# Products a block ahead of aggregation, sums a block later, one-hot in one instruction and two buffers

## The edit

On TensorE the products of block b+1 (in layer 1 also the hidden units of b+2) and the turning of the edge features of a block further on come before the aggregation of block b. ScalarE gets the same lead. VectorE joins block b, writes the row numbers of block b+4, and only then adds the window of block b-1. The one-hot is built by one `tensor_tensor` in place of eight `tensor_scalar`, into one of two buffers; the copy `rel` is gone. The far windows and the gathers are as they were.

```diff
-        rel = sb("rel", [P, TILES])
-        onehot = sb("onehot", [P, TILES, WINDOW])
+        onehot = sb("onehot", [P, 2, TILES, WINDOW])
...
 # TensorE
-            def features1(b, u, s):
+            def hidden(b, u, s):
 
                 pe.wait_ge(eaT_ready, s + (RING + 1))
...
                     last.then_inc(h_made, 1)
+
+            def features1(b, u, s):
+
                 for h in range(2):
                     pe.wait_ge(hT_ready, b * 2 + (RING + h + 1))
                     pe.wait_ge(joined, s * 2 + (RING + h - 1))
...
-                window(onehot).then_inc(agg_made, 1)
+                window(onehot[:, u % 2]).then_inc(agg_made, 1)
...
+                def stage_of(t, u, n):
+
+                    v = u + n
+                    if isinstance(t, int) and t * RING + v >= BLOCKS:
+                        return
+                    s = t * RING + (v + layer * BLOCKS)
+                    if n == ahead + 1:
+                        turn_edges(v % RING, s, t + (layer * ROUNDS + v // RING), F)
+                    else:
+                        stages[ahead - n](t * RING + v, v % RING, s)
...
                 def one_round(t):
                     rounds.load(t)
                     for u in range(RING):
-                        final = isinstance(t, int)
                         s = t * RING + (u + layer * BLOCKS)
+                        for n in range(1, ahead + 2):
+                            stage_of(t, u, n)
                         aggregate(u, s, *rounds.reach(u), messages_ready)
-
-                        if not (final and u == RING - 1):
-                            features(t * RING + (u + 1), (u + 1) % RING, s + 1)
-                        if not (final and u >= RING - 2):
-                            turn_edges((u + 2) % RING, s + 2, t + (layer * ROUNDS + (u + 2) // RING), F)
...
-            edges(1, F1, features1, lambda s, h: pe.wait_ge(joined, s * 2 + (RING + h + 1)))
+            edges(1, F1, (hidden, features1), lambda s, h: pe.wait_ge(joined, s * 2 + (RING + h + 1)))
...
 # ScalarE, for each u of a round: a due chunk's stage comes first, then
+                        v = u + ahead
+                        if not (final and v >= RING):
+                            turned(t * RING + v, v % RING, t * RING + (v + layer * BLOCKS))
+                        v = u + ahead - 1
+                        if not (final and v >= RING):
+                            post(t * RING + v, v % RING, t * RING + (v + layer * BLOCKS))
...
-            edges(0, block0, {2: lambda c, n: hidden0(n)})
+            edges(0, 1, turned0, messages0, {2: lambda c, n: hidden0(n)})
...
-            edges(1, block1, {1: lambda c, n: input1(n), 2: lambda c, n: hidden1(n), 3: lambda c, n: deviations1(c)})
+            edges(1, 3, turned1, hidden_units, {1: lambda c, n: input1(n), 2: lambda c, n: hidden1(n), 3: lambda c, n: deviations1(c)})
...
 # VectorE
+                def finish(b, s, lo, hi):
+
+                    dve.wait_ge(rel_set, s + (RING + 1))
...
+                    dve.wait_ge(agg_made, s + (RING + 1))
+                    add_window(lo).then_inc(agg_added, 1)
+                    dve.wait_ge(agg_added, s + (RING + 1))
+                    dve.sem_inc(dve_waited, 1)
...
-                        nc.vector.tensor_copy(rel[:, :], rel_all[:, ds(b * TILES, TILES)]).then_inc(rel_set, 1)
-                        nc.vector.tensor_copy(rel_far[:, :], rel_all[:, ds(b * TILES, TILES)]).then_inc(rel_set, 1)
-                        dve.wait_ge(rel_set, s * 2 + (RING + 2))
-                        build_onehot(onehot, rel).then_inc(onehot_ready, 1)
...
+                        before = not (first and u == 0)
+                        if before:
+                            nc.vector.tensor_copy(rel_far[:, :], rel_of(b - 1)).then_inc(rel_set, 1)
+                        nc.vector.tensor_tensor(onehot[:, u % 2], iota_row[:, :].unsqueeze(1).to_broadcast([P, TILES, WINDOW]),
+                                                rel_of(b).unsqueeze(2).to_broadcast([P, TILES, WINDOW]),
+                                                ALU.is_equal).then_inc(onehot_ready, 1)
+                        join(t, u, s)
+                        nc.vector.tensor_copy(idx[:, u, :], src_all[:, ds((b + RING) * TILES, TILES)]).then_inc(idx_ready, 1)
+                        if before:
+                            if u == 0:
+                                lo, hi = (dve.snap(r, min_val=0, max_val=N - 1) for r in (last_lo, last_hi))
+                            else:
+                                lo, hi = rounds.reach(u - 1)
+                            finish(b - 1, s - 1, lo, hi)
+                        if u in stages or u == RING - 1:
                             with dve.If(rounds.due() >= rounds.next_chunk() + 1):
...
+                nc.vector.tensor_copy(rel_far[:, :], rel_of(BLOCKS - 1)).then_inc(rel_set, 1)
+                finish(BLOCKS - 1, (layer + 1) * BLOCKS - 1, *rounds.reach(RING - 1))
```

More of the change, by code:

```diff
@@ L614, in aggregate @@
                         pe.wait_ge(far_onehot, rounds.next_far())
-                        window(onehot_far).then_inc(far_made, 1)
+                        window(onehot_far[:, :, :]).then_inc(far_made, 1)
                     pe.wait_ge(far_added, pe.snap(rounds.far, min_val=1))
@@ L649, in chunk_last, with edges @@
                     last.then_inc(ck_out_made, 1)
-            def edges(layer, F, features, messages_ready):
+            def edges(layer, F, stages, messages_ready):
                 rounds.start_layer()
-                turn_edges(0, layer * BLOCKS, layer * ROUNDS, F)
-                features(0, 0, layer * BLOCKS)
-                turn_edges(1, layer * BLOCKS + 1, layer * ROUNDS, F)
+                ahead = len(stages)
+                def stage_of(t, u, n):
[7 more added lines that the diff above has]
+                        stages[ahead - n](t * RING + v, v % RING, s)
+                for v in range(ahead + 1):
+                    for n in range(1, ahead + 2):
+                        if v - ahead - 1 + n >= 0:
+                            stage_of(0, v - ahead - 1, n)
                 def one_round(t):
@@ L690, in edges @@
                         chunk_last(layer, n)
-            edges(0, F0, features0, lambda s, h: pe.wait_ge(msg_ready, s * 2 + (RING + h + 1)))
+            edges(0, F0, (features0,), lambda s, h: pe.wait_ge(msg_ready, s * 2 + (RING + h + 1)))
             def turn_back(c, u):
@@ L746, in deviations1, with edges, one_round @@
                 nc.scalar.activation(ck_lnsd[:, :], ck_lnmv[:, :, 1], ACT.Sqrt, bias=eps_c[0:PN, :]).then_inc(ck_lnsd_ready, 1)
-            def edges(layer, one_block, stages):
+            def edges(layer, ahead, turned, post, stages):
                 rounds.start_layer()
-                with act.Fori(0, ROUNDS) as t:
+                for v in range(ahead):
+                    turned(v, v, v + layer * BLOCKS)
+                    if v < ahead - 1:
+                        post(v, v, v + layer * BLOCKS)
+                def one_round(t):
+                    final = isinstance(t, int)
                     rounds.load(t, META_DUE)
                     for u in range(RING):
-                        one_block(t * RING + u, u, t * RING + (u + layer * BLOCKS))
                         if u in stages:
@@ L760, in edges @@
                                     rounds.chunk_done()
+                        v = u + ahead
[4 more added lines that the diff above has]
+                            post(t * RING + v, v % RING, t * RING + (v + layer * BLOCKS))
+                with act.Fori(0, ROUNDS - 1) as t:
+                    one_round(t)
+                one_round(ROUNDS - 1)
                 with act.If(rounds.next_chunk() < CHUNKS):
@@ L764, in edges, with turned0, messages0 @@
                             stages[u](c, c + layer * CHUNKS)
-            def block0(b, u, s):
+            def turned0(b, u, s):
                 edge_features(u, s, HALF * F0, feat_made, s * 2 + (RING - 2))
+            def messages0(b, u, s):
                 for h in range(2):
@@ L771, in block0, with turned1, hidden_units @@
                     nc.scalar.activation(half, half, ACT.Relu).then_inc(msg_ready, 1)
-            def block1(b, u, s):
+            def turned1(b, u, s):
                 edge_features(u, s, HALF * F1, h_made, b * 2 + (RING - 2))
+            def hidden_units(b, u, s):
                 for h in range(2):
@@ L942, in normalized1, with edges, rel_of, build_far_onehot @@
                 last.then_inc(ck_yn_ready, 1)
-            def edges(layer, op, early, late):
+            last_lo, last_hi = dve.alloc_register("dve_last_lo"), dve.alloc_register("dve_last_hi")
+            def edges(layer, op, stages):
                 agg = (aggA, aggB)[layer]
                 rounds.start_layer()
-                def build_onehot(to, of):
+                def rel_of(b):
+                    return rel_all[:, ds(b * TILES, TILES)]
+                def build_far_onehot():
```

(59 more changed lines are left out.)

## The computation

```python
def _L0_gnn_ref(x, edge_index, edge_attr, We, be, W1, b1, W2, b2, gamma, beta):
    src = edge_index[0]
    dst = edge_index[1]
    msg = jax.nn.relu(x[src] + edge_attr @ We + be)
    aggr = jax.ops.segment_sum(msg, dst, num_segments=x.shape[0])
    h = x + aggr
    h = jax.nn.relu(h @ W1 + b1) @ W2 + b2
    ...  # batch norm over the nodes
    return jax.nn.relu(h)

def _L1_gnn_ref(x, edge_index, edge_attr, W1, b1, W2, b2, Ws, bs, Wn, bn):
    src, dst = (edge_index[0], edge_index[1])
    h = jax.nn.relu(edge_attr @ W1.T + b1)
    w = h @ W2.T + b2
    msg = w * x[src]
    agg = jax.ops.segment_sum(msg, dst, num_segments=x.shape[0])
    return jax.nn.relu(x @ Ws.T + bs + agg @ Wn.T + bn)

x = _layernorm(x + _L0_gnn_ref(x, ..., edge_attr_32, ...), axis=-1)
x = _layernorm(x + _L1_gnn_ref(x, ..., edge_attr_17, ...), axis=-1)
```

## Baseline

| what | value |
|---|---|
| time, median of 3 runs | 4021.58 us (4021.51 to 4022.65) |
| span of the profiled execution | 4019.5 us |
| POOL busy | 2998.7 us (75%) |
| PE busy | 2862.9 us (71%) |
| PEld busy | 2384.5 us (59%) |
| DVE busy | 1529.4 us (38%) |
| ACT busy | 729.7 us (18%) |
| chain that ended last | POOL 70%, issue 25%, all else 1% or less each |
| DMA, mean | 55 GB/s |

### One profiled run, no edit

One profiled execution on the slowest core, in us unless ns is written; L12 is line 12 of the kernel. 1 busy time (PEld: TensorE's weight loads), 2 busy tenths in 40 slices (PEclk: granted clock), 3 DMA queues, 4 the chain that ended last, 5 costly groups with the idle time before them and its releaser, 6 DMA issues.

```text
span 4019.5 us, 59570 instructions
## 1 busy us (share of the span) xinstructions
PE 2862.9 (71%) x15146; PEld 2384.5 (59%) x15147; DVE 1529.4 (38%) x6281; ACT 729.7 (18%) x1357; POOL 2998.7 (75%) x3227
## 2 busy tenths in 40 slices
PE   4656565666555655666578888887888888888787
PEld 3434443444444444444368877777777877888777
DVE  4333333333333333333443343333333333343333
ACT  3111111111111111111331111121112112211211
POOL 7777777777777777777567777777777777777776
PEclk9777767776777677777656667777777677666776
DMA  3222222222222222222232222222222222222221
GB/s 76 54 55 56 55 54 55 56 55 54 55 57 54 55 54 57 54 56 54 74 83 53 50 50 54 50 50 52 51 51 50 52 52 50 50 52 52 52 52 41
DMA packets 178094, 219.83 MB, mean 55 GB/s; under 512 B 61707, under 2 KB 127508, under 8 KB 178076
## 3 DMA queue, kind: packets, MB, share of 16 engines
q0 software_dynamic: 100352, 154.34, 19.1%
q1 hardware_dynamic: 77724, 65.27, 5.7%
HBM read 209.77 MB, written 9.60 MB: 55 GB/s over the span
## 4 chain that ended last, share of the span: by engine, by line
POOL 70%; issue 25%; PE 1%; DVE 1%; DMA 1%; POOLq 1%; ACT 1%; DVEq 0%; ACTq 0%; SPq 0%
POOL g L500 70%; DMA g<-in_x_dram,idx 1%; PE bank L609 1%; ACT shared L794 0%; POOLq L498 0%; POOLq L493 0%; PE bank L701 0%; POOLq L496 0%; DVE g L977 0%; ACT g L771 0%; DMA g<-x_rows,idx 0%; DMA shared<-in_src_dram 0%; DVE lnmv L1039 0%; ACT shared_f L807 0%; DVE reach L841 0%
## 5 line engine op out<-in xcount | busy, mean ns | idle before, releaser
L500 POOL DMA_INDIRECT g<-x_rows,idx x1568 | 1482.4, 945 | 480.8 <-issue 478.9
L500 POOL DMA_INDIRECT g<-in_x_dram,idx x1568 | 1482.1, 945 | 478.7 <-issue 475.6
L609 PE MATMUL bank<-onehot,g 128*96 128x96 f32 x6272 | 985.3, 324 | 1077.8 <-ACT g L771 766.2
L609 PEld LDWEIGHTS bank<-onehot,g 128*96 128x96 f32 x6272 | 867.9, 228 | 1245.3 <-ACT g L771 863.3
L977 DVE TENSOR_TENSOR g<-bank,g 128x384 f32<-128x384 f32 x784 | 432.0, 553 | 1342.9 <-DMA g<-in_x_dram,idx 621.1
L952 DVE TENSOR_SCALAR onehot<-iota_row,rel 128x96 f32<-128x96 f32 x3136 | 624.1, 291 | 14.1
L598 PE MATMUL bank<-V_s,hT 97*128 97x96 f32 x3136 | 549.1, 349 | 7.7
L590 PE MATMUL bank<-eaT,V_pad 68*96 68x128 f32 x3136 | 549.6, 350 | 0.5 <-ACT eaT L726 0.5
L598 PEld LDWEIGHTS bank<-V_s,hT 97*128 97x128 f32 x3136 | 530.6, 263 | 28.1 <-issue 27.9
L581 PE MATMUL bank<-We_diag,eaT 128*128 128x384 f32 x784 | 520.0, 762 | 0.0
L590 PEld LDWEIGHTS bank<-eaT,V_pad 68*96 68x96 f32 x3136 | 518.6, 226 | 1.1 <-ACT eaT L726 1.0
(11 more groups left out here) (95 smaller groups left out, 850.2 us busy)
## 6 DMA issues: line engine op xcount, KB each, us to landing
g<-in_x_dram,idx POOLq DMA_INDIRECT x1568
ea<-in_edge_attr_dram SPq DMA_DIRECT2D x196, 128.0 KB
g<-x_rows,idx POOLq DMA_INDIRECT x1568
ea<-in_edge_attr_dram SPq DMA_DIRECT2D x196, 68.0 KB
shared<-in_x_dram SPq DMA_DIRECT2D x25, 187.5 KB
ck_rows<-in_x_dram SPq DMA_DIRECT2D x25, 168.0 KB
x_rows<-shared_f SPq DMA_DIRECT2D x25, 168.0 KB
ck_rows<-x_rows SPq DMA_DIRECT2D x25, 168.0 KB
```

What stands on the lines that cost most here:

```text
L500: nc.gpsimd.indirect_dma_start(out=g[:, u, j * D:(j + 1) * D], out_offset=None, in_=table[:, :], in_offset=bass.IndirectOffsetOnAxis(ap=id ...
L609: last = nc.tensor.matmul(ps_agg[0:D, 0:WINDOW], g[:, u, j * D:(j + 1) * D], of[:, j, :], start=(j == 0), stop=(j == TILES - 1))
```

## On the chip

Change in run time: +1.2%.

The changed kernel takes 4069.95 us (median of 4 runs, 4068.68 to 4072.16) against 4021.55 us for the kernel before: a ratio of 1.0121, with a 95% interval of 1.0107 to 1.0135. It is slower by 48 us.

A forecast was written before the change was run, and what follows sets the result against it. The prediction took GpSimd's gathers to bound the kernel, with only the layers' ends adding to the path. It summed 4021.6 plus about 2 us to 4023.5 us, with a range of 4017 to 4031 us.

The forecast's parts named there:

- GpSimd's gathers bound the kernel, and work off that path is worth nothing: Gather loops of both layers: gathers wait only 4.6 us for other engines, so relieving VectorE and TensorE helps nobody waiting.
- The change leaves the gathers' number, form and order alone: Gather loops: 1568 gathers in 1959 us, one each 1.25 us (0.94 us instruction, 0.30 us issue), untouched by the change.
- The strongest way to slower: One-hot, once per block: long two-SBUF-input instruction holds up GpSimd's issue, 0.1 us each, 4061 us; all slower outcomes 0.11.
- The ends of the layers: After each layer's last join: both aggregation halves wait, about 1.5 us plus some 0.5 us, 4 us at most in all.
- A later aggregation eats only slack: Aggregation behind the products: costs a few microseconds of some 40 us before slot reuse; at best 4.6 us of waits go.

## Looking back

### Why the prediction was wrong

The changed kernel is slower because its single `tensor_tensor` for the one-hot reads both of its inputs from SBUF, and a gather that GpSimd starts more than about 0.05 us into that instruction is held up: of 129 gathers that started under the one-hot with 0.15 us or more of it to go, 116 ended 0.82 us after its end, and the other 13 had started less than 0.04 us into it. With the eight `tensor_scalar` put back in the changed kernel, and nothing else changed, the time was 4027.0 us instead of 4069.95 us. With one input of the instruction read from PSUM in layer 0 alone, the gather loop of layer 0 took 1957.0 us instead of 1986.7 us, while layer 1, left as it was, stayed at 1977.2 us (1977.9 us in the changed kernel).

- **GpSimd's gathers bound the kernel, and work off that path is worth nothing.** Right. Some 320 us of VectorE's busy time went, and TensorE's idle time before the aggregation fell from 1077.8 to 12.2 us, for no gain. With the new order but the old one-hot the kernel took 4027.0 us against 4021.86 us for the kernel before.
- **"The change leaves the gathers' number, form and order alone", so their 1.25 us stays.** This is the step that failed. Their duration is not theirs alone. The gathers' busy time grew from 2964.5 to 3011.4 us: 46.9 us of the 50.7 us by which the profiled span grew. Of the 53.9 us that the gathers of the changed kernel take over 944 ns each, 36.5 us fall on 115 gathers that started under the new instruction and 15.0 us on 24 that started up to 0.23 us before it; the 24 are back at 0.94 us in every run without the long instruction with two SBUF inputs, but why it reaches them stays open.
- **The strongest way to slower was named, and given too small a chance.** The prediction named a long instruction with both inputs in SBUF that holds up GpSimd's issue, at 0.1 us per block, a figure that no row gives, for 4061 us, and spread 0.11 over all ways to slower. The measured cost is 46.9 / 392 = 0.12 us per block, inside the gathers and not in the issue between them, which stayed at 955.2 us. That the price came so close is luck: the same instruction put alone into the kernel before cost 0.26 us per block (4124.84 us). It was set aside because the eight short instructions had left the gathers' median at 944 ns. That evidence fails for two reasons. The median says nothing on a cost that falls on one gather in twenty: in the slower kernel it is 944 ns too, with 146 of 3136 gathers above 980 ns. And the kernel before had no instruction of the new kind in its loop: its `tensor_tensor`s there (the join, the sums) read one input from PSUM, and its `tensor_scalar`s have one tensor input.
- **The sign stood in the rows, in their maximum.** The longest gather of the kernel before, 1274 ns, started under a set-up instruction of just this kind, 26 us into the kernel, and ended 0.82 us after its end:

```profile
26.47 0.55 DVE L887 TENSOR_TENSOR be_left<-be_left,be_part 3x384 f32<-3x384 f32 x1
26.56 1.27 POOL L500 DMA_INDIRECT g<-in_x_dram,idx  x1 [0.30 <-issue]
```

- **The cost could have been bounded from the trace of before, once the hold is taken as given.** Set a one-hot of 0.96 us where the first of the eight began, in the order of before, and let every gather that starts under it end 0.82 us after it: the sum of the delays over that trace is about 140 us, or about 85 us if the gathers of its first 0.05 us are left alone. The kernel before with that instruction alone took 103 us more (4124.84 us).
- **The ends of the layers, "4 us at most", of which the sum took 2.** Within its bound, and not the step that failed. The gap between the layers' gathers grew from 75.8 to 78.2 us and the tail from 20.4 to 21.8 us, together 3.8 us. But the same ends came to only 2.4 us with the old one-hot put back, 3.1 us with one input read from PSUM in layer 0, and 0.6 us with the one-hot in eight pieces; in the old order with the one long instruction they grew by 0.6 us too. So the part of it that the new order causes is not fixed better than that.
- **A later aggregation eats only slack.** Right: GpSimd's waits for it went from 4.6 to 3.7 us, where the prediction had named 4.6 us as the most to gain.

The timeline of the last block in the changed kernel shows where the time at the ends comes from:

```profile
4050.96 0.56 DVE L1004 TENSOR_TENSOR g<-bank,g 128x384 f32<-128x384 f32 x1 [4.23 <-DMA g<-x_rows,idx]
4051.43 0.16 DVE L1040 COPY idx<-src_all 128x8 int32 x1
4051.62 0.25 DVE L996 TENSOR_TENSOR aggB<-bank,aggB 96x96 f32 x1
...
4051.98 2.85 PE L611 MATMUL bank<-onehot,g 128*96 128x96 f32 x16 [6.21 <-DVE aggB L996]
...
4054.97 0.25 DVE L996 TENSOR_TENSOR aggB<-bank,aggB 96x96 f32 x1 [2.33 <-PE bank L611]
```

All sixteen products (2.85 us) now follow the last join. Before, eight of them had run ahead of it and the other eight took 1.59 us. From the start of the last join to the start of the last add it is 4.01 us now and was 2.35 us.

### What to carry to other kernels

When one engine bounds a kernel, ask of every instruction that a change adds to another engine whether it can make those of the bounding one longer: here fewer instructions and less busy time on VectorE cost 1.2%. Judge such a disturbance by the sum, the count and the maximum of the bounding engine's instructions, never by their median. Look also at what the longest of them stood beside. For a `tensor_tensor` beside a GpSimd that gathers, reading one input from PSUM took the whole cost away in layer 0 of this kernel (a gather loop of 1957.0 us in place of 1986.7 us, none of 65 gathers stretched); in layer 1 it was not tried. The `tensor_scalar` form, even eight times, is cheap here too (4027.0 us), and cutting the two-input instruction into pieces gives little back (4060.87 us against 4069.95 us).

### What the runs showed of the hardware

- A gather that started 0.05 us or more into the long one-hot of 0.96 us, with both inputs in SBUF, ended 0.82 us after the one-hot's end: 116 within 20 ns of that in the changed kernel, 245 in the kernel before with the one instruction. An undisturbed gather takes 0.94 us. Of the gathers that started in the one-hot's last 0.13 us (944 - 817 ns) none took over 947 ns (25 in the changed kernel, 28 in the kernel before with the one instruction). What it is in the gather that is held up, no run tells.
- The delay went either way, and the starts decided it with a sharp edge. Of the gathers that start up to 0.044 us after the long one-hot none is stretched, in three traces (13, 54 and 10 of them); the one-hot takes 0.99 to 1.03 us in place of 0.96 us. From 0.045 us on the gather loses, and takes up to 1.73 us (seven that started 0.045 to 0.050 us after it, in the kernel before with the one instruction). With one input from PSUM neither is stretched (13 gathers at the same distances, one-hot 0.96 us).
- One group was not explained: in layer 0 of the changed kernel 24 gathers started in the last 0.25 us or less of the sum into `ck_in` (one input in PSUM), with the row-number copy and the one-hot right behind it. All 24 took over 980 ns, 15.0 us in all. 14 of them took 1.86 to 1.99 us and ended 0.82 us after the one-hot's end, though it began 0.08 to 0.23 us after them; 10 took 1.00 to 1.13 us and ended 0.83 to 0.84 us after the end of the copy. With the eight `tensor_scalar`, with a one-hot from PSUM and with the one-hot in eight pieces 24 gathers each started at the same place, and all took 0.94 us. So it needs the long instruction with two SBUF inputs, but why that reaches back to a gather that began first was not settled.
- Other instructions stretch a gather a little. Of 452 gathers that started during a row of eight `tensor_scalar` 76 took over 980 ns, the longest 1022 ns. In the set-up of the kernel before, four gathers beside casts, a copy and a `tensor_scalar` took 1.13 to 1.26 us; no run tells what held them.
- What this disturbance costs depends on timing: the same 392 instructions cost 103 us in the old order and some 43 us in the new one (4069.95 against 4027.0 us).
